# Prologue loads and maxima split up, first conv blocks and first decoded columns moved to other buffers and banks

## What was changed

It does six things.

1. The look-up table and the conv bias get semaphores of their own; before, one semaphore counted all six small loads and VectorE waited for all of them. The conv bias is loaded second.
2. The scale is computed in three pieces: for the look-up table first, for W_in (the maximum over its four parts, then over the partitions), and for W_out with a second `partition_all_reduce` after the first three low halves. W_out's high and low halves are made late, among the z columns.
3. The 16 diagonals are one GpSimd product and no longer 16 VectorE instructions.
4. In the first tile, conv block 4 sums into `x1` and the last block reads its input from `xsplit`, so that they don't share `xs[:, 0, 0]` and the two `cin` slots with the others.
5. The first z columns and all decoded columns leave the ring of two banks and take turns in banks 3, 6 and 7, which the FFN begins to use in stage 2.
6. On each engine the prologue is put in another order: conv, dt and z projections alternate.

The order of the engines in the stages and the number of matmuls stay.

```diff
-        return ["T0", "T1", "T2", "T3", "dt", "X4", "X0", "X1", "X2", "X3", "z0", "z1", "z2", "z3", "sN"]
+        return ["T0", "T1", "T2", "T3", "X4", "dt", "X0", "X1", "X2", "X3", "sN"]
...
-    return (d(0) + n("T0", "T1") + ["s1"] + d(1) + ["y0"] + d(2) + ["o0"] + n("T2", "T3") + d(3, 4)
-            + d(5) + n("dt", "X4") + ["s2"] + d(6) + ["y1"] + n("X0") + d(7) + ["o1"] + d(8, 9)
-            + d(10) + n("X1") + ["s3"] + d(11) + n("X2") + ["y2"] + n("X3") + d(12) + ["o2"] + d(13, 14)
-            + d(15) + n("z0") + n("sN") + d(16) + f("F0", "F1") + ["y3"] + d(17) + n("z1") + ["o3"]
-            + d(18) + f("F2") + n("z2", "z3") + d(19) + f("F3"))
+    return (n("T0", "T1") + ["s1", "y0", "o0"] + n("T2", "T3") + n("dt", "X4") + ["s2", "y1"] + n("X0")
+            + ["o1"] + n("X1") + ["s3"] + n("X2") + ["y2"] + n("X3") + ["o2"] + n("z0", "sN")
+            + f("F0", "F1") + ["y3"] + n("z1") + ["o3"] + f("F2") + n("z2", "z3") + f("F3"))
+
+
+def early_turns():
+
+
+    return [(-1, f"z{c}") for c in range(SUB)] + [(t, f"D{k}{j}") for t in range(LAG) for k in range(SUB * STEP) for j in "ab"]
 
...
+    first_turns = early_turns()
+    for i, turn in enumerate(first_turns):
+        place_of[turn] = (2 + i % len(FFN_BANKS), i // len(FFN_BANKS))
+    TURN_BANKS = (0, 1) + FFN_BANKS
...
+
+            if i == 0 and f == KC:
+                return x1[:]
             return xs[:, i % HALVES, 0 if f == KC else f, :]
+
+        def conv_in(i, o):
+
+
+            return xsplit_flat[:, 0:HALO + TILE] if i == 0 and o == FB - 1 else cin[:, o % 2, :]
...
-                pool.wait_ge(s_big, KC + 3)
-                nc.gpsimd.partition_all_reduce(big[:], lowest[:], P, RMAX).then_inc(s_all, 1)
+                pool.wait_ge(s_lowest, 1)
+                nc.gpsimd.partition_all_reduce(big[:, 0:1], lowest[:, 0:1], P, RMAX).then_inc(s_all, 1)
+                pool.wait_ge(s_sel, 2 * 2 + 1)
+                nc.gpsimd.tensor_tensor(
+                    diag[:], fold[:].unsqueeze(1).unsqueeze(1).broadcast_to((P, PAIRS, 2, NST)),
+                    lut_sel[:].rearrange("p n q -> p q n").unsqueeze(3).broadcast_to((P, PAIRS, 2, NST)),
+                    ALU.mult).then_inc(s_diag, 1)
+                pool.wait_ge(s_wbig, 1)
+                nc.gpsimd.partition_all_reduce(big[:, 1:2], lowest[:, 1:2], P, RMAX).then_inc(s_wall, 1)
                 segments(0, 0)
                 weights(0, 0)
...
-                    if o >= 2:
+                    into = conv_in(i, o)
+                    if i == 0 and o == FB - 1:
+                        after = place(-1, "T3")
+                        act.wait_ge(after.filled, after.n + 1)
+                    elif o >= 2:
                         act.wait_ge(xs_ready.sem, xs_ready.now(i, o))
                     elif i > 0:
                         act.wait_ge(xs_ready.sem, xs_ready.now(i, 0))
-                    cin_steps.inc(nc.scalar.activation(cin[:, slot, 0:HALO], zero_c[:, 0:HALO] if i % HALVES == 0
+                    cin_steps.inc(nc.scalar.activation(into[:, 0:HALO], zero_c[:, 0:HALO] if i % HALVES == 0
...
-                    if o == 1:
+                    cin_steps.inc(nc.scalar.activation(halo[:, f, :], into[:, TILE:TILE + HALO], ACT.Copy))
+                    if o == 1 and i > 0:
                         act.wait_ge(xs_ready.sem, xs_ready.now(i, 2))
-                    conv_first.inc(nc.scalar.activation(conv_sum(i, f), cin[:, slot, 0:TILE], ACT.Identity,
+                    conv_first.inc(nc.scalar.activation(conv_sum(i, f), into[:, 0:TILE], ACT.Identity,
                                                         bias=conv_b_sb[:, f:f + 1], scale=conv_w_sb[:, f, 0:1]))
 
...
-                    act.wait_ge(s_scale, 1)
+                    act.wait_ge(s_wscale if which else s_scale, 1)
                     nc.scalar.activation(hi, src, ACT.Copy, scale=wscale[:, which:which + 1]).then_inc(s_hi, 1)
 
-                act.dma_start(lut_sb[:], vector_row(lut, CODES)).then_inc(s_small, 16)
+                act.dma_start(lut_sb[:], vector_row(lut, CODES)).then_inc(s_lut, 16)
+                act.dma_start(conv_b_sb[:], conv_b.rearrange("(f p) -> p f", p=P),
+                              allow_slow_non_contiguous=True).then_inc(s_convb, 16)
                 act.dma_start(dt_bias_sb[:], vector_row(dt_bias, HEADS)).then_inc(s_small, 16)
...
                 act.dma_start(conv_w_sb[:], conv_w.rearrange("(f p) k -> p f k", p=P)).then_inc(s_small, 16)
-                act.dma_start(conv_b_sb[:], conv_b.rearrange("(f p) -> p f", p=P),
-                              allow_slow_non_contiguous=True).then_inc(s_small, 16)
...
-                act.wait_ge(s_small, 96)
+                for n in range(2):
+                    high_half(n)
+                act.wait_ge(s_small, 64)
                 nc.scalar.activation(a_sb[:], a_sb[:], ACT.Exp).then_inc(s_alog, 1)
-                for n in range(3):
-                    high_half(n)
+                act.wait_ge(s_convb, 16)
+                conv_input(0, 4)
+                high_half(2)
                 dt_input(0)
-                high_half(3)
-                act.wait_ge(s_pair, 1)
-                conv_input(0, 4)
+                conv_input(0, 0)
                 dt_exponential(0)
                 conv_tanh(0, 4)
-                conv_input(0, 0)
-                codes_to_half(0)
                 conv_input(0, 1)
                 conv_tanh(0, 0)
-                codes_to_half(1)
+                act.wait_ge(s_pair, 1)
+                codes_to_half(0)
                 conv_input(0, 2)
+                z_tanh(0, 0)
                 conv_tanh(0, 1)
                 conv_input(0, 3)
                 conv_tanh(0, 2)
-                z_tanh(0, 0)
+                codes_to_half(1)
+                z_tanh(0, 1)
                 conv_tanh(0, 3)
-                z_tanh(0, 1)
                 z_tanh(0, 2)
-                z_tanh(0, 3)
                 small(0, 0)
                 decays(0, 0)
+                high_half(3)
+                z_tanh(0, 3)
                 codes_to_half(2)
                 codes_to_half(3)
                 for t in range(TILES):
@@ -1085,11 +1116,12 @@
...
-                    taken[0] += 1
+                    ring, order = ("early", first_turns) if (t, name) in first_turns else ("shared", turns)
+                    assert order[taken[ring]] == (t, name), (order[taken[ring]], t, name)
+                    taken[ring] += 1
...
-                        pe.wait_ge(s_diag, 2 * PAIRS)
+                        pe.wait_ge(s_diag, 1)
                         pe.wait_ge(s_lo, len(PIECES))
...
+                        if g == 0 and turn < 3:
+                            pe.wait_ge(turn_freed[2 + turn], len([i for i in range(turn, len(first_turns), 3)]))
...
                 pe.wait_ge(s_lo, 2)
+                all_transposed(-1, "T2")
+                all_transposed(-1, "T3")
+                project_conv(0, 4)
                 project_dt(0)
-                for f in CONV_ORDER:
-                    project_conv(0, f)
+                project_conv(0, 0)
+                project_conv(0, 1)
                 pe.wait_ge(s_lo, 3)
-                for c in range(SUB):
-                    project_z(0, c)
+                project_z(0, 0)
+                project_conv(0, 2)
+                project_z(0, 1)
+                project_conv(0, 3)
+                project_z(0, 2)
                 prepare(0, 0)
                 segment_sums(0, 0)
+                project_z(0, 3)
...
+                def scales(k):
+
+                    one = slice(k, k + 1)
+                    step(nc.vector.tensor_scalar(big[:, one], big[:, one], TINY, None, ALU.max))
+                    step(nc.vector.tensor_scalar(expo[:, one].bitcast(I32), big[:, one].bitcast(I32), 0x7F800000, None,
+                                                 ALU.bitwise_and))
+                    step(nc.vector.reciprocal(wscale[:, one], expo[:, one]))
+                    step(nc.vector.tensor_scalar(wscale[:, one], wscale[:, one], WS, None, ALU.mult))
...
+                nc.vector.tensor_tensor(fold[:], ident[:, 0:NST], ident[:, NST:P], ALU.add).then_inc(s_sel, 1)
+                dve.wait_ge(s_lut, 16)
+                step(nc.vector.tensor_reduce(big[:, 2:3], lut_sb[:], AX_X, ALU.max, apply_absolute_value=True))
+                scales(2)
                 ln_stats("u", 0, 0)
                 ln_stats("u", 0, 1)
 
@@ -1851,70 +1904,56 @@
                     nc.vector.tensor_reduce(win_max[:, k:k + 1], w_in_f[:, k, :], AX_X, ALU.max,
                                             apply_absolute_value=True).then_inc(s_big, 1)
                     ln_split("u", 0, k // 2, k % 2)
...
                 dve.wait_ge(s_big, KC)
-                nc.vector.tensor_reduce(lowest[:, 0:1], win_max[:], AX_X, ALU.max).then_inc(s_big, 1)
-
...
+                nc.vector.tensor_reduce(lowest[:, 0:1], win_max[:], AX_X, ALU.max).then_inc(s_lowest, 1)
...
+                dve.wait_ge(s_all, 1)
```

(99 more changed lines are left out.)

## The computation

```python
def mamba(u, W_in, conv_w, conv_b, W_out, A_log, D_param, dt_bias):
    proj = u @ W_in.T                       # 512 -> z 512, x 512, B 64, C 64, dt 8
    z, x, B, C, dt = split(proj)
    x, B, C = silu(causal_conv4([x, B, C], conv_w) + conv_b)
    dt = softplus(dt + dt_bias)
    dA = exp(dt * -exp(A_log))
    for t in tokens:                        # 8 heads of 64, state 64
        S = S * dA[t] + outer(dt[t] * x[t], B[t])
        y[t] = S @ C[t]
    y = (y + D_param * x) * silu(z)
    return y @ W_out.T
def ffn(x):                                 # gate, up: 512 -> 1376, down: 1376 -> 512
    h = silu(x @ lut[gate_idx].T) * (x @ lut[up_idx].T)
    return h @ lut[down_idx].T
x = x + layernorm(mamba(layernorm(x)))
x = x + layernorm(ffn(layernorm(x)))
```

## Where the time went without the edit

| | us |
|---|---|
| median of 3 runs (lowest, highest) | 1568.88 (1567.05, 1569.27) |
| the profiled execution's own time, and its span | 1568.46, 1566.7 |
| TensorE (PE) busy over the span | 1421.7 (91%) |
| VectorE (DVE), ScalarE (ACT), GpSimd (POOL) busy | 931.1, 636.4, 453.5 |
| 80 to 420 us of the span: PE busy, DVE busy, ACT busy | 271, 234, 199 of 340 |
| 500 to 600 us: PE busy | 100.0 of 100 |
| DVE idle before the taps of conv blocks 2 and 3 (59.46 us, 64.36 us) | 1.85 and 1.85 |
| DVE idle before z columns 2 and 3 (73.76 us, 76.35 us) | 4.49 and 1.90 |

### Its profile

How to read it: one execution, slowest core, us unless ns; L and a number is a source line. 1 busy time by engine, 2 the same in 40 slices (tenths; PEclk the granted TensorE clock), 3 DMA queues, 4 the chain that set the end, 5 groups by cost and what they waited for, 6 DMA issues and landing times.

```text
span 1566.7 us, 20158 instructions
## 1 busy us (share of the span) xinstructions
PE 1421.7 (91%) x7392; PEld 710.4 (45%) x7392; DVE 931.1 (59%) x1877; ACT 636.4 (41%) x1078; POOL 453.5 (29%) x689
## 2 busy tenths in 40 slices
PE   2668888788799999999999998999899999999998
PEld 1234444344445544455444544455455454444443
DVE  6666865587547654675557644775476546534333
ACT  4356555566544433343433433343434322232220
POOL 1032221332223243334233332334133424310201
PEclk9879998899999999999999999999999999999999
DMA  5022211321000021001110111012101110110101
GB/s 151 22 75 69 69 58 58 96 68 60 27 28 28 21 68 48 28 21 54 35 54 21 41 48 41 14 34 74 41 14 35 54 35 14 61 61 14 54 1 47
DMA packets 36626, 72.13 MB, mean 46 GB/s; under 512 B 5808, under 2 KB 5808, under 8 KB 36528
## 3 DMA queue, kind: packets, MB, share of 16 engines
q1 hardware_dynamic: 34640, 70.81, 14.3%
q10 hardware_dynamic: 1888, 0.03, 0.1%
HBM read 54.05 MB, written 16.78 MB: 45 GB/s over the span
## 4 chain that ended last, share of the span: by engine, by line
PE 67%; issue 13%; DVE 11%; ACT 4%; DMA 3%; POOL 2%; SPq 0%; ACTq 0%; POOLq 0%; DVEq 0%
PE bank L1244 22%; PE bank L1100 15%; PE bank L1258 11%; PE bank L1154 4%; PE bank L1204 4%; DVE mask L1441 3%; DVE xs L1470 2%; PE bank L1187 2%; PE bank L1200 2%; PE bank L1210 2%; DMA ut<-u 2%; DMA conv_b_sb<-conv_b 1%; PE bank L1111 1%; PE bank L1178 1%; DVE decay L1528 1%
## 5 line engine op out<-in xcount | busy, mean ns | idle before, releaser
L1244 PE MATMUL bank<-fxt,ffn_hi 128*128 128x512 f16 (+1 forms) x1408 | 428.0, 386 | 21.6 <-DVE gact L1589 19.2
L1244 PE MATMUL bank<-fxt,ffn_lo 128*128 128x512 f16 (+1 forms) x704 | 271.9, 386 | 0.0
L1244 PEld LDWEIGHTS bank<-fxt,ffn_hi 128*128 128x128 f16 (+1 forms) x1408 | 141.0, 101 | 196.9 <-DVE gact L1589 21.6
L1154 PE MATMUL bank<-mask,diag 128*128 128x416 f16 x640 | 130.5, 360 | 30.9 <-ACT yt L797 13.6
L562 POOL TENSOR_TENSOR state<-state,ex 64x512 f32<-64x512 f32 x32 | 36.0, 1126 | 408.4 <-PE bank L1200 408.4
L1441 DVE TENSOR_SCALAR mask<-codes_h 128x832 f16<-128x832 f16 x320 | 111.3, 407 | 52.5 <-PE bank L1154 51.0
L1589 DVE SCALAR_TENSOR_TENSOR gact<-gact,bank 128x512 f32<-128x512 f32 (+1 forms) x88 | 60.2, 684 | 127.9 <-ACT gact L814 127.0
L1258 PE MATMUL bank<-ffn_hi,h_hi 128*128 128x512 f16 (+1 forms) x352 | 133.5, 379 | 0.0
L1258 PE MATMUL bank<-ffn_hi,h_lo 128*128 128x512 f16 (+1 forms) x352 | 133.4, 379 | 0.0
L1258 PE MATMUL bank<-ffn_lo,h_hi 128*128 128x512 f16 (+1 forms) x352 | 133.3, 379 | 0.0
L814 ACT ACTIVATE gact<-bank,c_gate_half 128x512 f32<-128x512 f32 (+1 forms) x88 | 60.0, 682 | 158.6 <-PE bank L1244 158.6
(11 more groups left out here) (172 smaller groups left out, 2480.7 us busy)
## 6 DMA issues: line engine op xcount, KB each, us to landing
codes_sb<-codes SPq DMA_DIRECT2D x80, 208.0 KB, 3.4
ures<-u SPq DMA_DIRECT2D x32, 256.0 KB, 2.8
x_scratch<-x SPq DMA_DIRECT2D x32, 256.0 KB, 2.0
ut<-x_scratch SPq DMA_DIRECT2D x16, 512.0 KB, 3.5
xres<-x_scratch SPq DMA_DIRECT2D x32, 256.0 KB, 2.8
out<-dn SPq DMA_DIRECT2D x32, 256.0 KB, 2.1
ut<-u SPq DMA_DIRECT2D x15, 512.0 KB, 3.9
ffn_hi<-w_in_t SPq DMA_DIRECT2D x4, 580.0 KB, 9.7
```

Of the source, the lines that this page charges most:

```text
L1154: last = nc.tensor.matmul(p.bank[:, 0:COLS], diag[:, q].rearrange("p n m -> p (n m)"), mask[:, n, q, j * COLS:(j + 1) * COLS], start=(q == ...
L1244: last = nc.tensor.matmul(bank, wt[:, c0:c0 + w], fxt[:, half, k, :], start=(k == 0 and n == 0), stop=(k == KC - 1 and n == 2))
```

## Measured

New time over old: 0.9845, so faster.

The changed kernel took 1543.03 us (1541.44 to 1549.07, 4 runs) against 1568.76 us: 25.7 us less, a ratio of 0.9845 with a 95% interval of 0.9817 to 0.9873. The forecast was 1532 us, in a range of 1512 to 1552 us.

A forecast was written before the change was run, and what follows sets the result against it. No engine was taken as full: a chain through VectorE bounds the prologue, TensorE's waits on two shared banks the first two stages. 1568.9 - 13 (prologue) - 24 (stages) = 1532 us, range 1512 to 1552.

The forecast's parts named there:

- TensorE is held by the ring of two banks in the first two stages, and a part of those waits comes back as waits for data: Stages 0 and 1: 36 us of TensorE's waits lose their cause, part returns as data waits; two thirds, 24 us, gained.
- From the third stage on an earlier start moves the end by as much: From the third stage on: TensorE is close to full, so an earlier start there moves the end by as much.
- The scale comes 6.6 us sooner, and all of that is counted as gained: Prologue: waiting for the look-up table alone and moving W_out's maximum brings the scale 4.29 + 2.28 = 6.6 us sooner.
- A little over half of VectorE's waits for z columns and conv blocks go, 5.5 us, and 2 us of the diagonals: Prologue, VectorE: of 6.4 us z waits and 3.7 us conv waits some 5.5 us go, of the diagonals about 2 us.
- The four named waits: Prologue, VectorE: two z waits (6.4 us) and two conv waits (3.7 us), of which a little over half was to go.
- The prologue's term: Prologue: sooner scale, fewer z and conv waits and moved diagonals together save about 13 us.
- The sum: Whole kernel: 1568.9 - 13 - 24 = 1532 us.
- the stages' term: Stages 0 and 1: 24 us gained, two thirds of TensorE's 36 us of waits on the two banks.
- The way to the other side: Prologue and stages: W_out's late low half, GpSimd's diagonals and ScalarE's copy order add some 6 us, 1575 us; slower 0.03.

## Afterwards

### Why the prediction was right in direction and range, and where it missed

The main cause of the measured gain is that decoding and the rest of stages 0 and 1 no longer share two banks. With the decoded columns' move to three banks alone the kernel took 1553.9 us against 1568.6 us, 14.7 us less; with the new prologue alone it took 1563.6 us, 5.0 us less; both together took 1543.0 us, 25.7 us less. The trace shows the mechanism: waits of projections and of decoding on each other's copies (15.3, 13.6 and 7.0 us) are gone, and TensorE's idle time in these two stages fell from 62.8 to 47.5 us, and to 47.9 us with the banks alone. With two banks for the decoded columns in place of three the kernel took 1557.4 us. Each of these kernels also has more banks in use than before, and a shared ring of as many banks was not run.

- **TensorE is held by the ring of two banks in the first two stages, and a part of those waits comes back as waits for data.** Right in kind, too high in size. The forecast counted 24 us, two thirds of 36. The stages went from 340.4 us to 325.5 us in one profile and 319.2 us in another of the same program, so 15 to 21 us; TensorE's idle time fell by 15.3 and 15.8 us, and the rest of the 21 us is its busy time, 272.2 us there against 277.6 us before. What came back is named in the trace: 5.7 us for yt (the transposed y, before the out projection), 6.5 us for x (what that projection makes, before the transposes), 4.9 us more for xsplit (the next tile's input), 3.0 us more for cin (a conv block's input), and 6.6 us more for the decoder's own copies. The last was not foreseen: decoding with two banks of its own still waited 18.5 us for them, with three banks 10.8 us, and that third bank was worth about 3.5 us at the end.
- **From the third stage on an earlier start moves the end by as much.** Right: from the first FFN product to the end it took 1128.0 us before and 1128.1 us after.
- **The scale comes 6.6 us sooner, and all of that is counted as gained.** The first half is right, since the first low halves began 6.6 us earlier (28.43 to 21.82 us). The second half is the step that failed. ScalarE's new list puts conv block 4's input, a wait of 6.29 us for TensorE, ahead of the high half that VectorE's next low half needs, and VectorE stood for 8.28 us. With those two entries of the list exchanged the wait was 0.21 us and the prologue ended at 75.14 instead of 80.88 us. With the exchange the prologue ended 10.4 us sooner than before the change. This order stood in the diff, and the forecast had not followed it. Besides, 2.28 of the 6.6 us were W_out's maximum, which VectorE still makes in 2.28 us further on; they could bring the scale forward and not shorten VectorE's work.
- **A little over half of VectorE's waits for z columns and conv blocks go, 5.5 us, and 2 us of the diagonals.** The four named waits, 10.1 us, did go, but three others of 2.37, 2.37 and 3.27 us took their place, so that about 2 us were left of them. Nor was all of the 4.49 us among them owed to the two banks: with the old prologue kept and two banks for the decoded columns the same wait was 2.98 us. With the 8.28 us at the low half VectorE's idle time in this stretch was 17.1 us before and 18.0 us after. The diagonals brought their 2.7 us. The prologue's term was 13 us and it measured 4.6 us in the trace and 5.0 us at the end. This is the mis-sized term, and 2.5 of the 4.6 us were luck: the first eight masks took 2.36 us and not 4.89 us, which the forecast had not counted.
- **The sum.** 13 + 24 = 37 us was forecast, and 25.7 us came; the prologue's term was 8 us too high and the stages' term about 3 us. The prologue's own terms, 6.6 + 5.5 + 2, add up to 14.1 us and not to 13, and without the 2.28 us that stayed as work they come to 11.8 us, near the 10.4 us measured with the two entries exchanged. The range of 20 us to each side held the result because the stages' term had been cut by a third for new waits: with all 36 us the forecast would have been 1520 us, 23 us too low.
- **The way to the other side** (W_out's late low half holding the first decode): it did not come. VectorE waited 0.66 us for its high half, the low half was made by 74.5 us, and the first decode began at 77.1 us, behind its masks. GpSimd's single diagonal operation took 1.92 us and was done at 28.9 us.
- **The parts' sum.** 5.0 + 14.7 = 19.7 us, and not 25.7 us. Run again the whole change took 1543.95 us, so its gain was no chance. But the intervals of the parts are wide, 2.5 to 6.6 us and 12.4 to 18.0 us, against 19.9 to 28.7 us for the whole, and the executions differ in granted clock. A straight line in the mean granted clock through 44 executions of six kernels, 1.1 us for each 0.001, puts all at a like clock: the prologue then brings 6.8 us, the banks 17.3 us, and the whole change 24.0 us, with standard errors of 0.5 to 0.6 us. By this estimate the two parts simply add up. TensorE's idle time in the two stages says the same, 47.9 us with the banks alone and 47.5 and 47.0 us with the whole change. No run fixed the clock, so that it explains the 6 us is inferred.

### What to carry to other kernels

When two producers share a ring of buffers in a fixed order, each waits for the other's readers; look in the waits for an instruction that is released by something that has nothing to do with its data. Where buffers lie idle, as three banks did here until the third stage, give one of the streams a ring of its own: even two banks brought 11.2 us. When in-order lists are rearranged, write down for each entry that waits what stands behind it in the same list and who needs that: one entry in the wrong place cost 5.7 us, nearly the 6.6 us by which the scale came sooner. Work that is moved is not work that is saved; take it out of the sum. Sum the idle time of the engine that bounds a stretch before and after, since named waits that vanish say little if the sum stays.

### What the runs showed of the hardware

**The granted clock differs between executions of one program.** The changed kernel's two profiles have nearly the same list of waits and a different stretch at 320 to 340 us (granted clock 0.66 and 1.00), first the slower:

```profile
320.00:340.00 20.00, 16.96 (x56) 8.44 (x57) 13.91 (x39) 9.32 (x17) 6.01 (x10) 0.66 0.24 65
```

```profile
320.00:340.00 20.00, 16.25 (x84) 8.78 (x83) 18.76 (x47) 14.30 (x27) 8.23 (x13) 1.00 0.23 65
```

Both come out of the same idle time of 3.56 us, which ended on the same copy of decoded columns. TensorE in the slower one, then in the faster one:

```profile
323.04 2.95 PE L1186 MATMUL bank<-mask,diag 128*128 128x416 f16 x8 [3.56 <-ACT ffn_lo L805]
...
333.43 4.14 PE L1186 MATMUL bank<-mask,diag 128*128 128x416 f16 x16
```

```profile
324.82 1.58 PE L1186 MATMUL bank<-mask,diag 128*128 128x416 f16 x8 [3.56 <-ACT ffn_lo L805]
...
330.32 2.99 PE L1186 MATMUL bank<-mask,diag 128*128 128x416 f16 x16
```

Eight matmuls took 2.95 us and 1.58 us: the level of 1.2 GHz against 2.4 GHz. The slower execution was 1.78 us ahead at these eight (323.04 against 324.82 us) and 3.11 us behind at the next masks (333.43 against 330.32 us), so it lost 4.9 us in this one place, and 1.15 us more on the sixteen that follow (4.14 against 2.99 us). The Trainium skill, "TensorE: Matmul & The Clock Gate", part 1, states that the throttled state is the default, that activity releases it, and that the count of slow matmuls of one kernel varies from run to run; the traces agree, with 2.95 against 1.58 us for the same eight, here behind a gap in the middle of the kernel. These two executions differ by 5.9 us in their spans, nearly all of it from this place. All eight of the changed kernel range over 7.6 us (1541.44 to 1549.07), the two slowest at the lowest mean clock, 0.959. So gains of a few microseconds in a stretch with idle gaps are not told by a few runs; compare TensorE's idle time in the stretch as well, which was 47.5 and 47.0 us in these two.

**VectorE's masks were slow beside GpSimd's products.** Before, VectorE's first eight masks took 4.89 us while GpSimd multiplied x by dt and D; after, they took 2.36 us, and that GpSimd work (64.0 to 67.3 us) stood mostly beside VectorE's waits; the z column that ran beside it took its usual 0.69 us. Both kernels with the old prologue and the new banks show 4.89 us again. VectorE before and then after:

```profile
76.96 4.89 DVE L1441 TENSOR_SCALAR mask<-codes_h 128x832 f16<-128x832 f16 x8
```

```profile
75.72 2.36 DVE L1482 TENSOR_SCALAR mask<-codes_h 128x832 f16<-128x832 f16 x8
```

GpSimd in the kernel before:

```profile
76.89 1.04 POOL L536 TENSOR_TENSOR xdt<-xtok,dt 128x512 f32<-128x512 f32 x1 [27.08 <-ACT xtok L781]
77.89 1.17 POOL L540 TENSOR_TENSOR xd<-xtok,d_sb 128x512 f32<-128x512 f32 x1
79.23 1.25 POOL L547 TENSOR_TENSOR xtok<-xdt,ex 128x512 f32<-128x512 f32 x1 [0.17 <-POOL xd L540]
```

The Trainium skill, "SBUF — State Buffer", section "SBUF: two separate sides", states that the two engines share a pair of ports, and that a GpSimd instruction and a VectorE one in a two-port mode exclude each other for their whole length. The rows agree: 3.5 us of GpSimd work stand beside the masks, the masks take 2.5 us longer, and two of the three GpSimd products take 1.17 and 1.25 us where all three took 1.04 us after the change. That is read from the overlap; no run moved it alone. The forecast had not counted it, and it is as large as the diagonals' part.
